# Gate logits from centred tokens in fp32, one power for the token norm, new instruction orders

### What is the reference?

```python
xn = (x - mean(x)) / sqrt(var(x) + 1e-5)                    # layer norm, no weights

# branch 1: causal linear attention, 16 heads of 8
q, k, v = elu(xn @ Wq + bq) + 1, elu(xn @ Wk + bk) + 1, xn @ Wv + bv
lin = (running sum of k v^T applied to q) / (q . running sum of k + 1e-6)

# branch 2: gated mixture, 16 experts, head dimension 64
logits = normalize(xn, rows) @ normalize(sim_matrix, columns) - sigmoid(gates)
gated  = relu(logits)       # an inactive token gets its two largest experts instead
rw     = softmax(gated where active, else -inf)             # routing weights
q, k, v = [sum over e of rw[:, e] * (xn @ proj[e]) for proj in (q_proj, k_proj, v_proj)]
attn   = softmax(causal(q @ k^T / 8)) @ v
moe    = sum over e of (rw[:, e] * attn) @ o_proj[e]

out = x + lin @ Wo + bo + moe
```

### What was edited?

The gate logits no longer use the split `xn`. ScalarE subtracts the mean from each token tile (`center`), TensorE transposes the result in fp32 (`center_transpose`), ScalarE copies it out of PSUM (`keep_centered`), and four fp32 matmuls with the normalised similarity matrix give the logits. The norm of a token is then the square root of D times its variance, so one power of the guarded variance replaces the reciprocal, product and guard; the factor D goes into `sim_guard`. The fp16 split of the similarity matrix goes. `sim_unit` and `gexp` move from PSUM to SBUF, `found2` from SBUF to PSUM. The orders of calls are new on all four engines: `xt_low` comes after the logits on VectorE, `w3_high(0)` follows four centrings, two copies and both `xt_high` on ScalarE, `elu_exp(1)` and `elu_relu(1)` stand between ScalarE's first y blocks, and on TensorE `weights_transpose` stands before `y(0, 0)`, `project(2)` after `y(0, 2)`, `k_to_tokens` after `y(1, 2)`. Cut are the declarations of semaphores, `gate_exp` and `weigh` with their new place of `gexp`, GpSimd's order behind `y_add(1, 0)`, and the orders late in the kernel of ScalarE and VectorE.

```diff
@@ -15,6 +15,8 @@
 BIG = 1.0e30
 LN_EPS = 1e-5
 NORM_EPS = 1e-12
+
+LEAST_VAR = NORM_EPS * NORM_EPS * LN_EPS / P
 DEN_EPS = 1e-6
 READER = "VSSVSSVS", "VSVSVSVS", "VSVSVSVS", "VSVSVSSV"
@@ -89,23 +91,24 @@
         sim_sq = sb("sim_sq", [P, E])
         sim_n = sb("sim_n", [E, 2])
         sim_diag = sb("sim_diag", [E, E])
-        sim_hi = sb("sim_hi", [P, E], F16)
-        sim_lo = sb("sim_lo", [P, E], F16)
+        sim_unit = sb("sim_unit", [P, E])
         sig = sb("sig", [P, 2, E])
         sigmoid = sb("sigmoid", [P, E])
         stats = sb("stats", [P, NT, 6])
         mv = sb("mv", [P, NT, 2])
         var_eps = sb("var_eps", [P, NT])
-        var_inv = sb("var_inv", [P, NT])
-        ratio = sb("ratio", [P, 2, NT])
+        neg_mean = sb("neg_mean", [P, NT])
+        var_or_least = sb("var_or_least", [P, NT])
         rstd = sb("rstd", [P, NT])
         length_inv = sb("length_inv", [P, NT])
+        centered = sb("centered", [P, NT, D])
+        centered_t = sb("centered_t", [P, T])
         xn = sb("xn", [P, NT, D])
         xt_hi = sb("xt_hi", [P, T], F16)
         xt_lo = sb("xt_lo", [P, T], F16)
         logits = sb("logits", [P, NT, E + 9])
         top2 = sb("top2", [P, NT, 8])
-        found2 = sb("found2", [P, NT, E + 9])
+        gexp = sb("gexp", [P, NT, E])
         busy = sb("busy", [P, NT])
         gate_arg = sb("gate_arg", [P, NT, E])
         weight = sb("weight", [P, NT, E])
@@ -163,11 +166,9 @@
                                          for n in range(4)]
-        small = [0, NT * E, NT * E + 8 * NT, NT * E + 9 * NT, NT * E + 10 * NT,
-                 (NT + 1) * E + 10 * NT]
-        cosines, top8, total, total_inv, sim_unit = (out_ps[:, a:b] for a, b in zip(small, small[1:]))
-        cosines, top8 = (t.rearrange("p (i n) -> p i n", i=NT) for t in (cosines, top8))
-        gexp = b_ps[:, 0:NT * E].rearrange("p (i n) -> p i n", i=NT)
+        small = [0, NT * E, NT * E + 8 * NT, NT * E + 9 * NT, NT * E + 10 * NT, 2 * NT * E + 19 * NT]
+        cosines, top8, total, total_inv, found2 = (out_ps[:, a:b] for a, b in zip(small, small[1:]))
+        cosines, top8, found2 = (t.rearrange("p (i n) -> p i n", i=NT) for t in (cosines, top8, found2))
         def qk_ps(i):
@@ -379,8 +382,8 @@
             def length_inverse():
-                pool.wait_ge(ratio_step, 2)
-                g.tensor_tensor(length_inv[:, :], ratio[:, 1, :], neg_half[:, :], ALU.pow).then_inc(length_ready, 1)
+                pool.wait_ge(least_ready, 1)
+                g.tensor_tensor(length_inv[:, :], var_or_least[:, :], neg_half[:, :], ALU.pow).then_inc(length_ready, 1)
             def lin_low():
@@ -461,8 +464,8 @@
             inverse_deviation(0)
+            sim_inverse()
             inverse_deviation(1)
-            sim_inverse()
             length_inverse()
             lin_low()
             w3_low(0)
@@ -530,6 +533,18 @@
                 act.wait_ge(w3_loaded[n], 16)
                 a_.activation(w3_hi[:, part, :], stage[:, part, :], ACT.Copy).then_inc(w3_hi_ready, 1)
+            def center(i):
+
+                act.wait_ge(mean_ready, i // (NT // 2) + 1)
+                a_.activation(centered[:, i, :], x[:, i, :], ACT.Identity, bias=neg_mean[:, i:i + 1])\
+                  .then_inc(centered_ready, 1)
+
+            def keep_centered(n):
+
+                act.wait_ge(centered_tr_ready, n + 1)
+                a_.activation(centered_t[:, n * T // 2:(n + 1) * T // 2], g_ps[2 + n][:, 0:T // 2], ACT.Copy)\
+                  .then_inc(centered_t_ready, 1)
+
             def xt_high(n):
                 act.wait_ge(xt_ready, n + 1)
@@ -626,66 +641,72 @@
                               ACT.Copy).then_inc(probs_t_ready, 1)
-            cast_identities()
+            center(0)
+            center(1)
+            center(2)
+            center(3)
+            keep_centered(0)
+            keep_centered(1)
+            lin_high()
             xt_high(0)
-            lin_high()
             xt_high(1)
             w3_high(0)
+            gate_exp()
             w3_high(1)
             elu_exp(0)
-            gate_exp()
+            w3_high(2)
             elu_relu(0)
-            w3_high(2)
-            elu_exp(1)
-            elu_relu(1)
             w3_high(3)
             y_scale(0, 1)
             y_scale(0, 2)
-            keep_weights()
+            elu_exp(1)
             y_scale(0, 4)
             y_scale(0, 5)
+            elu_relu(1)
             y_scale(0, 7)
-            cast_future()
+            keep_weights()
             y_scale(1, 1)
+            k_tokens()
             y_scale(1, 3)
-            k_tokens()
-            place_k(0)
             y_scale(1, 5)
             y_scale(1, 7)
+            place_k(0)
+            place_k(1)
+            cast_identities()
+            cast_future()
+            place_k(2)
             eo_high()
-            place_k(1)
-            place_k(2)
-            qk_high(0)
             y_scale(2, 1)
             y_scale(2, 3)
+            qk_high(0)
+            qk_high(1)
             y_scale(2, 5)
             keep_qk(0)
-            qk_high(1)
             y_scale(2, 7)
             y_scale(3, 1)
             soft_exp(0)
             y_scale(3, 3)
+            probs_out(0)
             keep_qk(1)
-            probs_out(0)
             y_scale(3, 5)
+            y_scale(3, 6)
...
@@ -709,20 +730,16 @@
                 dve.wait_ge(mv_ready, (n + 1) * NT // 2)
                 v.tensor_scalar(var_eps[:, tiles], mv[:, tiles, 1], LN_EPS, None, ALU.add).then_inc(var_ready, 1)
-            def variance_inverse():
-
-                dve.wait_ge(var_ready, 2)
-                v.reciprocal(var_inv[:, :], var_eps[:, :]).then_inc(var_ready, 1)
-
-            def length_squared():
-
-                dve.wait_ge(var_ready, 3)
-                v.scalar_tensor_tensor(out=ratio[:, 0, :], in0=mv[:, :, 1], scalar=float(D), in1=var_inv[:, :],
-                                       op0=ALU.mult, op1=ALU.mult).then_inc(ratio_step, 1)
+            def negate_mean(n):
+
+                tiles = slice(n * NT // 2, (n + 1) * NT // 2)
+                dve.wait_ge(mv_ready, (n + 1) * NT // 2)
+                v.tensor_scalar(neg_mean[:, tiles], mv[:, tiles, 0], -1.0, None, ALU.mult).then_inc(mean_ready, 1)
             def length_guard():
-                dve.wait_ge(ratio_step, 1)
-                v.tensor_scalar(ratio[:, 1, :], ratio[:, 0, :], NORM_EPS * NORM_EPS, None, ALU.max).then_inc(ratio_step, 1)
+
+                dve.wait_ge(mv_ready, NT)
+                v.tensor_scalar(var_or_least[:, :], mv[:, :, 1], LEAST_VAR, None, ALU.max).then_inc(least_ready, 1)
             def sim_square():
@@ -731,7 +748,7 @@
             def sim_guard():
                 dve.wait_ge(sim_norm_ready, 1)
-                v.tensor_scalar(sim_n[:, 0:1], y_ps[2][0:E, 0:1], NORM_EPS * NORM_EPS, None, ALU.max)\
+                v.tensor_scalar(sim_n[:, 0:1], y_ps[2][0:E, 0:1], NORM_EPS * NORM_EPS, float(D), ALU.max, ALU.mult)\
                  .then_inc(sim_guarded, 1)
             def sigmoid_sum():
@@ -754,15 +771,7 @@
             def sim_scale():
                 dve.wait_ge(sim_inverse_ready, 1)
-                v.tensor_tensor(sim_unit, sim, y_ps[2][:, 0:E], ALU.mult).then_inc(sim_step, 1)
-
-            def sim_high():
-                dve.wait_ge(sim_step, 1)
-                v.tensor_copy(sim_hi[:, :], sim_unit).then_inc(sim_hi_ready, 1)
-
-            def sim_low():
-                dve.wait_ge(sim_hi_ready, 1)
-                v.tensor_tensor(sim_lo[:, :], sim_unit, sim_hi[:, :], ALU.subtract).then_inc(sim_ready, 1)
+                v.tensor_tensor(sim_unit[:, :], sim, y_ps[2][:, 0:E], ALU.mult).then_inc(sim_ready, 1)
             def xt_low(n):
                 cols = slice(n * T // 2, (n + 1) * T // 2)
@@ -978,30 +987,28 @@
             mean_variance(0)
             mean_variance(1)
             sim_square()
+            negate_mean(0)
             guard_variance(0)
             token_stats(2)
             token_stats(3)
             mean_variance(2)
             mean_variance(3)
+            sim_guard()
+            negate_mean(1)
+            normalise(0)
+            sigmoid_sum()
+            length_guard()
             guard_variance(1)
-            sim_guard()
-            variance_inverse()
-            normalise(0)
+            sim_diagonal()
             normalise(1)
-            length_squared()
+            sim_scale()
             normalise(2)
-            length_guard()
             normalise(3)
-            sim_diagonal()
-            sigmoid_sum()
-            xt_low(0)
-            sim_scale()
-            sim_high()
-            xt_low(1)
-            sim_low()
             sigmoid_inverse()
             scale_cosines()
             gate_logits()
+            xt_low(0)
+            xt_low(1)
             find_largest()
             find_idle()
             gate_argument()
@@ -1010,23 +1017,23 @@
             weigh()
             total_weight()
             invert_total()
-            elu(0)
```

(117 more changed lines are left out.)

### What does the profiler show before the change?

One profiled execution on the slowest core, in us unless ns is written; L12 is line 12 of the kernel. 1 busy time (PEld: TensorE's weight loads), 2 busy tenths in 40 slices (PEclk: granted clock), 3 DMA queues, 4 the chain that ended last, 5 costly groups with the idle time before them and its releaser, 6 DMA issues.

```text
span 56.3 us, 1883 instructions; the slowest of 8 cores (54.6 to 56.3 us)
## 1 busy us (share of the span) xinstructions
PE 50.7 (90%) x748; PEld 37.4 (66%) x748; DVE 40.6 (72%) x124; ACT 34.6 (61%) x85; POOL 43.8 (78%) x50
## 2 busy tenths in 40 slices
PE   3994999999989999999999999999974999999920
PEld 3983658347555443866897565678753899999910
DVE  1919976888995868499599957988997749009920
ACT  1705085599999789999050699897564879700000
POOL 6941999894899789989999999969549588995000
PEclk9999999999999999999999999999999999999999
DMA  0534999995007436696269999700000000000023
GB/s 0 128 131 130 266 290 251 316 403 190 0 0 221 128 72 74 92 88 105 96 215 236 218 195 230 154 23 6 12 0 0 12 0 0 0 12 0 0 82 105
DMA packets 5801, 6.31 MB, mean 112 GB/s; under 512 B 2448, under 2 KB 3856, under 8 KB 5792
## 3 DMA queue, kind: packets, MB, share of 16 engines
q1 hardware_dynamic: 5648, 6.08, 43.6%
q10 hardware_dynamic: 144, 0.10, 0.9%
HBM read 5.33 MB, written 0.59 MB: 105 GB/s over the span
## 4 chain that ended last, share of the span: by engine, by line
PE 74%; ACT 8%; DMA 6%; DVE 4%; issue 3%
PE y_ps L1079 9%; PE y_ps L1081 8%; PE y_ps L1080 8%; PE out_ps L1308 7%; PE g_ps L1175 7%; DMA x<-x_in 6%; PE g_ps L1318 3%; PE g_ps L1231 3%; PE g_ps L1106 3%; ACT w_hi L531 3%; PE g_ps L1294 3%; PE g_ps L1220 3%; ACT elu_r L551 2%; PE y_ps L1091 2%; PE y_ps L1294 2%
## 5 line engine op out<-in xcount | busy, mean ns | idle before, releaser
L404 POOL TENSOR_TENSOR acc_s<-acc_s,y_tmp 128x384 f32<-128x384 f32 x13 | 13.4, 1036 | 1.2 <-ACT y_tmp L587 0.5
L587 ACT ACTIVATE y_tmp<-y_ps,rw 128x192 f32<-128x192 f32 x26 | 9.4, 422 | 4.4 <-PE y_ps L1081 4.3
L1079 PE MATMUL y_ps<-w_hi,xt_hi 128*128 128x384 f16 x32 | 10.5, 329 | 0.2 <-ACT acc_s L587 0.2
L1080 PE MATMUL y_ps<-w_lo,xt_hi 128*128 128x384 f16 x32 | 10.4, 326 | 0.0
L1081 PE MATMUL y_ps<-w_hi,xt_lo 128*128 128x384 f16 x32 | 10.4, 326 | 0.0
L892 DVE SCALAR_TENSOR_TENSOR acc_v<-y_ps,rw,acc_v 128x192 f32<-128x192 f32 x22 | 8.1, 410 | 1.9 <-PE y_ps L1081 1.8
L437 POOL TENSOR_TENSOR mixed_lo<-mixed,mixed_hi 128x512 f16<-128x512 f32 x6 | 6.8, 1159 | 1.3 <-ACT mixed_hi L612 1.3
L394 POOL TENSOR_TENSOR w_lo<-stage,w_hi 128x768 f16<-128x768 f32 x4 | 6.7, 1684 | 1.2 <-ACT w_hi L531 1.2
L1091 PE MATMUL y_ps<-warm_bf 128*32 128x128 bf16 x48 | 5.6, 312 | 0.9 <-POOL warm_bf L361 0.9
L1091 PEld LDWEIGHTS y_ps<-warm_bf 128*32 128x32 bf16 x48 | 4.9, 145 | 1.0 <-POOL warm_bf L361 0.9
L1079 PEld LDWEIGHTS y_ps<-w_hi,xt_hi 128*128 128x128 f16 x32 | 3.1, 97 | 3.5 <-ACT acc_s L587 0.7
(11 more groups left out here) (167 smaller groups left out, 126.7 us busy)
## 6 DMA issues: line engine op xcount, KB each, us to landing
rw_spread<-rw_rows SPq DMA_DIRECT2D x4, 512.0 KB, 12.2
stage<-w_in SPq DMA_DIRECT2D x4, 384.0 KB, 8.1
out_pack<-out_pack_in SPq DMA_DIRECT2D x1, 722.0 KB, 10.5
v_rows<-v_ones SPq DMA_DIRECT2D x1, 288.0 KB, 2.5
v_blocks<-v_rows SPq DMA_DIRECT2D x4, 72.0 KB, 3.5
x<-x_in SPq DMA_DIRECT2D x2, 128.0 KB, 3.4
lin_pack<-lin_pack_in SPq DMA_DIRECT2D x1, 256.0 KB, 5.3
q_groups<-q_t SPq DMA_DIRECT2D x4, 64.0 KB, 2.0
```

The lines of the kernel that those rows point to most:

```text
L404: g.tensor_tensor(acc_s[:, i, :, :], acc_s[:, i, :, :], y_tmp[:, count % TMP, :, :], ALU.add)\
L587: a_.activation(dst, bank[:, u * W3:(u + 1) * W3], ACT.Copy, scale=rw[:, i, 2 * p + u:2 * p + u + 1]).then_inc(y_read["S"], 1)
L1079: t_.matmul(dst, lh, rh, start=True, stop=False)
L1080: t_.matmul(dst, lh, rl, start=False, stop=False)
```

### How fast was the old version?

| | before |
|---|---|
| runs | 58.21, 58.31 us |
| profiled execution | 58.07 us |
| its span, slowest core (core 5) | 56.3 us |
| spans of the 8 cores | 54.6 to 56.3 us |
| TensorE busy | 50.7 us (90%) |
| GpSimd busy | 43.8 us (78%) |
| VectorE busy | 40.6 us (72%) |
| ScalarE busy | 34.6 us (61%) |
| chain that ended last | TensorE 74%, ScalarE 8%, DMA 6%, VectorE 4%, issue 3% |

### What was expected?

The prediction took TensorE's almost unbroken matmuls as the bound from the first y blocks on. It summed 58.26 + 1.0 (later y(0, 6) and k_to_tokens) - 0.4 (clock, late orders) = 58.9 us, and forecast 58.8, range 57.3 to 60.0.

### Faster or slower?

The kernel now needs 3.5% more time.

The changed kernel is slower. Its median is 62.06 us over 11 runs (60.32 to 63.31), against 58.70 us over 10 runs of the kernel before; the ratio is 1.0348, with a 95% interval of 1.0269 to 1.0427.

A forecast was written before the change was run, and what follows sets the result against it.

The forecast's parts named there:

- The logits would come at 9.9 us: Front: gate logits about where they were; xt_high(1) ends about 10.6 us, w3_high(0) starts there, 2.3 us later than 8.36.
- of the same size: Front, TensorE: four new fp32 transposes cost like the four old ones, 1.52 us, partly filling time of warm matmuls.
- The routing weights would be ready at 13.4 us: Gate, ahead of the expert mix: routing weights come about as before, 13.4 us against 13.62.
- GpSimd's four low parts run without a break and end at 18.2 us: Expert weight split: 1.68 us each from 11.5 us, before ended at 17.2; y(0, 6) starts 0.6 us later than 17.59.
- 0.44 us of k_to_tokens: TensorE behind y(0, 6): work formerly done before it now still to come; with y(0, 6)'s delay about +1.0 us.
- 0.4 us won by an earlier clock and better late orders: Whole stream: allowance of 0.4 us for 2.4 GHz coming sooner and for the better late orders.
- Fewer holes would raise the clock sooner: TensorE before its projections, at 1.2 GHz before: longer unbroken work may bring 2.4 GHz sooner; part of the 0.4 us.
- The 1.09 us hole in TensorE's stream: At 41.88 us before: issue time that no semaphore explains, taken as staying at 1.09 us.
- The sum: Whole kernel: 58.26 + 1.0 - 0.4 = 58.9 us, while 58.8 us was predicted.

The follow-up runs named there:

- the fillers: Changed kernel without the 30 warm matmuls in and behind the front (5, 7, 6 and 12), first 30 kept; 62.68 us, ratio 1.0791.
- spread early: Changed kernel with the four transfers filling rw_spread issued right behind the weights, from expert-weight rows instead of routing weights; 63.21 us, ratio 1.0830.

### Why was the prediction wrong?

The prediction said 58.8 us, within 2% of before, with a range that ended at 60.0. The kernel took 62.06 us in the median, against 58.70 before; ratio 1.0348 (1.0269 to 1.0427), and 1.057 by the medians.

**The main cause.** The change puts TensorE on the path that feeds everything else in the first 12 us: four fp32 transposes of centred tokens, warm matmuls and four fp32 logit products all stand before the last transposes of xn, and ScalarE splits the expert weights only behind those. That stretch runs at whichever clock TensorE has. In the profile of the changed kernel five cores had 2.4 GHz in nearly all of it and started the split at 9.0 to 9.8 us; three had 1.2 GHz and started at 11.7 to 11.9 us. The five ended at 56.1 to 57.8 us of span, the three at 59.2 to 61.5, and the time is that of the slowest of eight.

The numbers that show it are the times from VectorE's first statistics of x to the split, in which a later arrival of x does not count: 5.6 to 6.0 us on the five, 7.4 to 7.9 on the three. With the first 30 warm matmuls taken away the changed kernel needs 7.96 us on all eight cores, has no core under 60.2 us, and took 64.87 us in one run, which includes a second loss of clock late on its slowest core (the other seven ended at 60.2 to 61.4 us). The same removal costs the kernel before only 0.5 us (58.84 against 58.36, ratio 1.0113; its cores lost 1.1 us on average, all of it behind the low parts of the weights). There the split started at 7.8 to 9.0 us with the warm matmuls and at 7.9 to 9.0 without, 4.1 to 5.4 us behind the first statistics; without them it waited for the transfer of the weights on all eight cores, and with them the chain that ended last runs through that transfer on five.

The Trainium skill, page "TensorE: Matmul & The Clock Gate", section "What's actually happening", says that the half-rate clock is the default and activity releases it, and that the number of slow matmuls varies from run to run of one kernel. The traces show such a spread between the cores of one execution: with the new front behind the old later orders, the granted clock was first recorded at full at 3.6 us on one core and at 17.1 us on another. Early was not safe either, as the first of these was back at half from 7.1 to 17.3 us and ended last.

**Step by step.**

- *The logits would come at 9.9 us, the second high part of xn would end at 10.6, and the weight split would start there.* This is the first step that failed. It is right for no core: the high part ended at 9.4 us on a quick core (core 4) and at 11.8 us on core 0, the slowest. The prediction priced the new transposes as "of the same size" as the old and put them partly into time that warm matmuls filled; but the warm matmuls stayed, 18 of them in the way, and the logits were not priced at all. They took 1.52 us of the chain at 1.2 GHz and 0.80 at 2.4. One sum was made for eight cores, where a sum for the slower clock was needed. It cost 1.0 us of the forecast: y(0, 6), the first block of products that needs the last low part of the weights, was put at 18.2 us and started at 19.17 on core 0.
- *The routing weights would be ready at 13.4 us.* They were at 14.7 us on core 0 and at 12.4 us on core 4: the same miss.
- *GpSimd's four low parts run without a break and end at 18.2 us, y(0, 6) starts there.* The mechanism held, and the 6.46 us for four parts were sized well. But they ended at 19.0 us on core 0 and 16.7 us on core 4. What earlier low parts would be worth was not tested: with the first split moved 1.8 us earlier, the second high part still stood behind the gate's exponentials, the last low part ended at 19.1 us on the slowest core, and the kernel took 62.68 us.
- *Behind y(0, 6) the stream would be as before, but for 0.44 us of k_to_tokens and 0.4 us won by an earlier clock and better late orders.* This is the second step that failed, and the larger one: from the start of y(0, 6) to the end it was 38.7 us on the slowest core before and 42.3 on core 0 after, 3.6 us more where 0.04 were forecast. The other cores have part of this too (below). The hole of the next point is 1.5 us of core 0's 3.6; the work of k_to_tokens is in the stream later, at 21.8 us instead of 16.7, and its own price was not separated.
- *Fewer holes would raise the clock sooner* (part of those 0.4 us). Wrong in sign where it counts. The profile before had shown projections at 0.44 us for 512 columns, so the slow clock in the front was in plain sight; the question to ask was what a slow clock would do to the new order, not whether it would be cured.
- *The 1.09 us hole in TensorE's stream, at 41.88 us before, would stay.* It did not stay one size. In the changed kernel it was 2.56 us on core 0, 1.56 on core 5, 1.01 on core 1, 0.79 on core 7, 0.55 on core 3, and under 0.5 on the others. Behind the longest the granted clock fell to half from 44.3 to 47.8 us, which no clock record of the kernel before shows in that place.
- *The sum.* Its terms give 58.9 us (58.26 + 1.0 - 0.4); 58.8 was forecast. The difference decides nothing.

**How the loss divides.** Cut each core's span where GpSimd's last low part ends, since y(0, 6) waits for it. Before, that end is at 16.3 to 17.3 us and 38.3 to 39.1 us follow. In the changed kernel it is at 16.4 to 17.2 us on the quick cores, no later than before, and at 19.0 to 19.3 on the three late cores; what follows is 39.5 to 40.6 us on seven cores and 42.5 on core 0. So the late front costs three cores some 2 us, and everything behind it costs every core 1 to 2 us, and core 0 more, by its hole and the half clock behind. In the profiled execution the quick cores alone would have put the slowest span at 57.8 us, 1.5 above the 56.3 before; the three late cores put it at 61.5.

The two halves of the change bear this out, and they do not add. The new front with the old later orders took 60.88 us (ratio 1.0479, against a before of 58.25): its low parts end late, at 17.6 to 20.7 us, and behind them it needs 38.5 to 39.8 us, about as before. The old front with the new later orders took 62.18 us (ratio 1.0608): its low parts end early, at 15.3 to 16.4 us, and behind them it needs 40.1 to 45.5 us. There TensorE stood up to 3.0 us for the routing weights before its first y block, and on the three cores where it stood longest the granted clock was at half in the next blocks. In the changed kernel the late front hides most of that wait (1.0 us on quick cores, 0.2 or less on the three late cores).

**What the fp32 passes are worth.** With centred tokens and similarity matrix in fp16 and every call but one cast in its place, the time from the first statistics of x to the split fell from 7.9 to 6.0 us on the slowest cores and from 5.6 to 4.8 on the quickest, and the split started at 8.1 to 10.0 us on all cores. The median fell from 62.06 to 60.10 us, and by the medians the ratio fell from 1.057 to 1.031; the two medians of before differ by 0.43 us (58.70 and 58.27). The ratio of 1.0339 (1.0262 to 1.0416) is as good as the changed kernel's 1.0348, but that one rests on its two fastest runs. So the fp32 passes are shown to make the front late; that they are worth about 1.5 us of the time (62.06 - 60.10, less 0.43) is an estimate. What is left, 60.10 against 58.27, lies behind the front in its profile: the low parts of this kernel end at 15.5 to 17.4 us, about as before, and 39.2 to 41.0 us follow, where 38.3 to 39.1 followed before. Which of the later orders makes that was not separated. Taking the fillers away made the kernel slower (62.68 us, every core at 58.9 us or more in the profile).

The Trainium skill, page "FP8 and Floating Point Precision", section "TensorE Precision Notes", says that a true fp32 product takes four passes. The traces agree in direction: at the slow clock the four logit products took 1.73 us in fp32 and 0.30 us in fp16.

**The hole.** TensorE's instructions come in packets of 16 KB, one transfer each. Start of a fetch and end of the hole behind it, from the trace's records of the instruction queue (the last row is a hole in another place):

| kernel, core | fetch starts us | hole ends us | hole us |
|---|---|---|---|
| before, 5 | 40.3 | 42.98 | 1.09 |
| changed, 0 | 40.5 | 43.09 | 2.56 |
| changed, 5 | 37.2 | 40.07 | 1.56 |
| changed, 7 | 39.0 | 41.65 | 0.79 |
| changed, 2 (softmax scores) | 32.9 | 35.65 | 1.55 |

Each of these holes ends 2.6 to 2.9 us after its fetch began, whatever its length; over all holes of 0.5 us and more in linear attention in these two profiles it is 2.4 to 2.9 us. On core 0 the fetch began at 40.5 us, when the last packets of the 2 MB spread of routing weights landed (40.7 us). In the stretch from 36 to 44 us of that core (DMA share of forty slices, and packets by queue):

```profile
DMA  9999999999999999997743500000001000000000
...
q1 hardware_dynamic: 461, 0.88, 54.5%
q8 instruction: 1, 0.02, 0.9%
```

The engines are full until 40 us and only one instruction packet passes; the spread is late because the front is late. With the spread moved ahead of the stretch, no core stood longer than 0.6 us behind 40 us, but that kernel lost up to 2.6 us and its clock elsewhere. A queue behind the spread is not needed for a hole: on core 1 the last packets of the spread landed at 38.2 us, the fetch began at 42.6, and TensorE stood 1.01 us; on core 3 it was 36.3, 40.0 and 0.55 us. So the spread may lengthen a hole, as on core 0, and what decides its length stays open. The Trainium skill, page "Runtime: NRT & Kernel Launch", section "Instruction fetch mechanics", says that the sequencer fetches 16 KiB blocks through a DMA queue of its own and that the cost is mostly hidden. The traces agree on size and queue (six packets, 0.10 MB); hidden it was not, in a stretch of very short matmuls.

### What carries over to other kernels?

Before moving work ahead of a stage that feeds all engines, ask what that stretch costs at TensorE's slow clock, and whether anything but TensorE was the bound there before; here the front that waited for transfers hardly felt the slow clock, and the one that waited for TensorE lost 2.3 us by it. With eight cores, price the worst core: a front some 2 us late on three cores of eight set the time, though the other five were not late at all. Price the long stretch behind the front as well: here it grew by 1 to 2 us on every core, which a look at the first 18 us could not show. And an order of calls is tuned to its front: the new later orders behind the old front took as long (62.18 us) as the whole change (62.06), because the early front left TensorE standing up to 3.0 us.

### What did the runs show of the hardware?

- The clock rose at very different times on the cores of one execution (first recorded at full at 3.6 to 17.1 us with the new front alone). On core 7 of the changed kernel the granted clock was 1.0 from 4.0 us, 0.5 from 7.4, and 1.0 again from 14.3. From 4.0 to 7.4 TensorE was busy for 2.09 of 3.4 us, with one wait of 1.09 us in it; from 7.4 to 14.3 it was busy throughout.
- The same work at the two levels: four fp32 logit products took 0.80 us of the chain at 2.4 GHz and 1.52 at 1.2, two fp32 transposes 0.37 and 0.62.
- Half clock came with or right behind waits of TensorE in four places: a hole of 2.56 us in linear attention (core 0 of the changed kernel, half clock from 44.3 to 47.8 us), a wait of 2.82 us for routing weights (old front, new orders: 12.8 to 16.2 us), one of 2.57 us for `q_groups` (spread early: 29.3 to 32.8 us), and one of 1.19 us in the softmax attention (changed kernel without its first 30 warm matmuls, core 7: 45.2 to 52.0 us). The waits of 1.0 us for routing weights on the quick cores of the changed kernel were not followed by it where the clock is on record.
- The mean granted clock of a core can read 1.000 though its front ran at 1.2 GHz: core 1 of the changed kernel has no clock record at all, and its logits took as long as core 7's, whose clock is recorded at half.
- A packet of TensorE's instructions took 0.9 to 2.0 us as a transfer, and after the holes in linear attention of the kernels before and after TensorE went on 2.4 to 2.9 us after it began.
